# Attention stage: padded 128-row tiles, the new keys as a 17th page, a longer pipeline, and VectorE normalising the probabilities in place

## The chip, the core and the metric

One core of a Trainium2 chip runs the whole program. The engines are TensorE (PE; its weight loads are listed apart, as PEld), VectorE (DVE), ScalarE (ACT), GpSimd (POOL) and SyncE (SP, which here only issues DMAs). The metric is the device time of one execution in microseconds (us), lower is better. Three runs of the kernel before gave 1892.35, 1895.33 and 1897.6 us, so a median of 1895.33 us.

## The reference, cut to what matters

The program is a stack of four conditioned feed-forward layers on x of 32 batches x 32 tokens x 512. The change touches only the second layer's paged attention:

```python
q = _rope(_rmsnorm(q, q_norm_w), pos)      # 32 batches, 32 tokens, 32 heads of 128
k = _rope(_rmsnorm(k, k_norm_w), pos)      # 8 key/value heads
kc = k_cache[block_table].reshape(bsz, L, HK, D)     # L = 16 pages x 32 keys = 512
vc = v_cache[block_table].reshape(bsz, L, HK, D)
k_all = jnp.concatenate([kc, k], axis=1)             # 544 keys
v_all = jnp.concatenate([vc, v], axis=1)
scores = jnp.einsum('bqhd,bkhd->bhqk', q, k_all) * SCALE
scores = jnp.where(valid[:, None, None, :], scores, -1e+30)
probs = jax.nn.softmax(scores, axis=-1)
o = jnp.einsum('bhqk,bkhd->bqhd', probs, v_all)
```

Four query heads share one key/value head, so one batch and one key/value head give a block of 4 x 32 = 128 query rows against 544 keys.

## The kernel before, in words

The stages run one after another, each in a block of its own with one instruction stream per engine: the kernel of the convolution, the first feed-forward layer, the projections to queries, keys and values, the attention, the output projection, the experts, and the rest. Inside a block every engine runs its stream strictly in the written order, and waits only on semaphores (`wait_ge`). `x.sem_inc(gate, 1)` puts a small semaphore instruction of its own between a wait and the instruction behind it; it is used where that instruction reads a per-partition scalar that another instruction has just written.

The attention does 256 units: 32 batches x 8 key/value heads. A unit `n` has slot `s` (batch modulo 2) and head `h`; the first 16 and the last 16 units are written out, the 14 turns of 16 units between are a loop on each engine (`unit_steps`). For one unit:

- ACT rounds the 512 cached keys to the upper part `kh` (`high_parts`); DVE and POOL subtract it from the keys to get the lower part `kl` (`low_keys`: DVE 384 columns, POOL 128). The 128 query columns and the 32 new keys are split by DVE in four small instructions (`small_highs`, `small_lows`).
- PE multiplies queries and keys in three passes (`score`, through the helper at lines 114 to 116), 256 and then 288 columns, into `sc`.
- DVE adds the mask, scales and takes the maximum in one instruction with an accumulator read behind it (line 1315, "shift"), ACT takes the exponential with its sum (line 1248), DVE the reciprocal of the sum (line 1326), and POOL multiplies the 544 columns by it into `pn` (line 1203).
- PE transposes the 544 columns (`turn`, lines 1364 and 1365); ACT moves four of the tiles out (`move_main`), DVE the fifth, 32 rows (`move_new`).
- PE multiplies with the values (`mix`): eight half passes on 128-row tiles (line 1378) and two on a 32-row tile for the new values (line 1379). ACT moves the result out (`move_out`, line 1229).

In step `n` PE does score(n), mix(n-3), turn(n-1). DVE does shift(n), the lower keys of n+1, the reciprocal of n and the move of n-1; ACT does the move out of n-3 ahead of the exponential of n. SP loads a batch's keys (16 pages), queries and new values when the slot is free; POOL also issues the gathers of the value rows (line 1091), one in each of four units.

Of the kernel before, what the change touches and what calls it, by code (L numbers as in the profile page):

```python
# [21 lines left out]
P = 128  # L22
# [1035 lines left out]
class CacheLoads:  # L1058

    def __init__(self, nc, c, d, g):  # L1060
        self.nc, self.d, self.g = nc, d, g
        self.keys = [c.sb("a_kb0", [P, NPP, HK, PSIZE])]
        self.values = [c.sb("a_vb0", [P, VCH, HK * D])]
        self.rows = [c.sb(f"a_vidx{n}", [P, VCH], I32) for n in range(2)]
        self.k_in, self.v_in = ([c.sem(f"att_{x}{n}") for n in range(2)] for x in ("k_in", "v_in"))
        self.rows_taken, self.gate = c.sem("att_rows_taken"), c.sem("att_gate_pool")

    def second_slot(self, c):
        self.keys.append(c.sb("a_kb1", [P, NPP, HK, PSIZE]))
        self.values.append(c.sb("a_vb1", [P, VCH, HK * D]))  # L1070
# [24 lines left out]
def attention_phase(nc, d, g, cache):  # L1095


    G = REP * S
    assert G == P
    with ExitStack() as ctx:  # L1100
# [3 lines left out]
        qk = [c.sb(f"a_qk{n}", [P, GROUPS, G]) for n in range(2)]  # L1104
        vn = [c.sb(f"a_vn{n}", [S, HK * D]) for n in range(2)]
# [3 lines left out]
        sm, pr, pn = ([c.sb(f"a_{x}{n}", [P, KEYS]) for n in range(2)] for x in ("sm", "pr", "pn"))  # L1109
        ptm, ptn = [c.sb(f"a_ptm{n}", [P, VCH, G]) for n in range(4)], [c.sb(f"a_ptn{n}", [S, G]) for n in range(4)]  # L1110
        kh, kl = ([c.sb(f"a_k{x}{n}", [P, KEYS], F32R) for n in range(2)] for x in ("h", "l"))
        qh, ql = ([c.sb(f"a_q{x}{n}", [P, G], F32R) for n in range(2)] for x in ("h", "l"))
# [10 lines left out]
        small_high, small_low = c.sem("att_small_high"), c.sem("att_small_low")  # L1123
        high, low, low_g = (c.sem(f"att_{n}") for n in ("high", "low", "low_gpsimd"))
        NU = B * HK
        TURN = 2 * HK
        TOP = NPP // 4

        def unit_steps(eng, step):

            for u in range(TURN):
                step(u, u, 0, True)
            with eng.Fori(1, B // 2 - 1) as i:
                for u in range(TURN):
                    step(i * TURN + u, u, i, True)
            last = B // 2 - 1
            for u in range(TURN):
                step(last * TURN + u, u, last, u < TURN - 2)
# [9 lines left out]
        def final(n):  # L1148
            return isinstance(n, int) and n == NU - 1
# [5 lines left out]
        with nc.Block() as block:  # L1155
            @block.sync
            def _(sp):
                def load(b, s):
                    if not early(b, 1):

                        cache.load_keys(sp, b, s, None if early(b, 2) else lambda: sp.wait_ge(scored, (b - 1) * HK))
                    sp.dma_start(qk[s][:], g["qk_scr"][at(b)].rearrange("o p g r -> (o p) g r")).then_inc(qk_in[s], 16)
                    if not early(b, 2):
                        sp.wait_ge(mixed, (b - 1) * HK)
                    sp.dma_start(vn[s][:], g["v_scr"][bass.ds(b * S, S), :]).then_inc(vn_in[s], 16)
# [16 lines left out]
            def _(pool):  # L1182
                def low_keys(n, u, i):

                    v, slot, h = u % 2, u // HK, u % HK
                    pool.wait_ge(high, n + 1)
                    nc.gpsimd.tensor_tensor(pages(kl[v], 0, TOP), kb[slot][:, 0:TOP, h, :], f32(pages(kh[v], 0, TOP)), ALU.subtract).then_inc(low_g, 1)  # L1187

                def step(n, u, i, more):
                    v, h, s = u % 2, u % HK, u // HK  # L1190
                    if h == 3 and not early(n, HK) and not (isinstance(n, int) and n >= NU - HK):

                        if u < HK:
                            pool.wait_ge(mixed, i * TURN)
                            cache.take_rows(pool, i * 2 + 1, 1)
                        else:
                            pool.wait_ge(mixed, i * TURN + HK)
                            cache.take_rows(pool, i * 2 + 2, 0)
                    pool.wait_ge(inverse, n + 1)
                    if not early(n, 2):  # L1200
                        pool.wait_ge(turned, n - 1)
                    pool.sem_inc(cache.gate, 1)
                    nc.gpsimd.tensor_scalar(pn[v][:], pr[v][:], rc[:, v:v + 1], 1.0, ALU.mult, ALU.mult).then_inc(normed, 1)  # L1203
                    if more:
                        low_keys(*ahead(n, u, i, 2))
                    if 3 <= h < 3 + VCH and not early(n, HK) and not (isinstance(n, int) and n >= NU - HK):
                        cache.load_values(1 - s, h - 3)

                for n in range(2):
                    low_keys(n, n, 0)  # L1210
# [6 lines left out]
            def _(act):  # L1217
# [13 lines left out]
                def high_parts(n, u, i):  # L1231

                    v, slot, h = u % 2, u // HK, u % HK
                    if h == 0:
                        act.wait_ge(k_in[slot], (i + 1) * (16 * NPP))
                    if not early(n, 2):
                        act.wait_ge(scored, n - 1)
                    nc.scalar.activation(pages(kh[v], 0, NPP), kb[slot][:, :, h, :], ACT.Copy).then_inc(high, 1)  # L1238

                def step(n, u, i, more):  # L1240
                    if not early(n, 3):
                        w = (u - 3) % TURN
                        move_out(n - 3, w % 2, w // HK, w % HK)
                    act.wait_ge(shifted, n + 1)
                    if not early(n, 2):
                        act.wait_ge(normed, n - 1)
                    v = u % 2
                    nc.scalar.activation(pr[v][:], sm[v][:], ACT.Exp, bias=mx[:, v:v + 1], scale=-1.0,  # L1248
                                         accum_out=den[:, v:v + 1]).then_inc(exped, 1)
                    if not early(n, 1):  # L1250
                        move_main(n - 1, (u - 1) % 4)
                    if more:
                        high_parts(*ahead(n, u, i, 2))

                for n in range(2):
                    high_parts(n, n, 0)
                unit_steps(act, step)
                move_main(NU - 1, (NU - 1) % 4)
                for u in range(TURN - 3, TURN):
                    move_out(NU - TURN + u, u % 2, 1, u % HK)  # L1260

            @block.vector
            def _(dve):
                def move_new(n, q):
# [3 lines left out]
                    nc.vector.tensor_copy(ptn[q][:], tpn[:, q % 2, :]).then_inc(moved_n, 1)  # L1268
# [12 lines left out]
                def low_keys(n, u, i):  # L1281

                    v, slot, h = u % 2, u // HK, u % HK
# [3 lines left out]
                def queries_and_new(n, u, i):  # L1287
                    h, slot = u % HK, u // HK
                    return u % 2, qk[slot][:, h, :], qk[slot][:, HK + h // REP, (h % REP) * S:(h % REP + 1) * S]

                def small_highs(n, u, i):

                    v, queries, new = queries_and_new(n, u, i)
                    if u % HK == 0:
                        dve.wait_ge(qk_in[u // HK], (i + 1) * 16)
                    nc.vector.tensor_copy(qh[v][:], queries)
                    nc.vector.tensor_copy(kh[v][:, CACHE:KEYS], new).then_inc(small_high, 1)

                def small_lows(n, u, i):
# [842 lines left out]
```

## Time and profile before

| | |
|---|---|
| median of 3 runs | 1895.33 us (1892.35 to 1897.6) |
| profiled execution | 1901.29 us, span 1899.6 us |
| attention, first score matmul to the last move out | 629.25 to 1350.07 us of the span |
| busy share of the span | TensorE 89%, VectorE 64%, ScalarE 43%, GpSimd 42% |
| TensorE clock granted over the span | 0.958 of 2.4 GHz |

A row of the timeline gives start and duration in us, the engine, the line, the operation, output and input tiles (buffer numbers left out), how many instructions are merged, and in brackets the idle time ahead of it and what ended it. A row of grouped instructions gives busy us and the mean ns of one.

### The profile page before, as it was taken

How to read it: one execution, taken by the hardware profiler on the slowest of the kernel's cores; microseconds unless marked ns; L12 is line 12 of the kernel's file. 1: busy time of each engine (PE TensorE's matmuls, PEld its weight loads, DVE VectorE, ACT ScalarE, POOL GpSimd, SP SyncE). 2: the span in 40 equal slices, each digit the busy share in tenths (PEclk: the TensorE clock that was granted, in tenths of full speed). 3: DMA queues.
4: the chain of work that ended last, by engine and by line, in shares of the span. 5: the costliest groups of instructions: out<-in, count | busy, mean ns of one | idle time of the engine just before them, and what ended most of it. 6: DMA issues, size and time to landing. Idle time of an engine off the chain costs nothing. (4 is left out here: it accounts for less than half of the span.)

```text
span 1899.6 us, 35160 instructions
## 1 busy us (share of the span) xinstructions
PE 1697.2 (89%) x9858; PEld 1433.4 (75%) x9858; DVE 1216.2 (64%) x3717; ACT 814.6 (43%) x1772; POOL 797.9 (42%) x936
## 2 busy tenths in 40 slices
PE   0789895999999799999999999999699984769988
PEld 0778774888887698999999999989588852548767
DVE  7244534999991588878778888878345433744673
ACT  1111113554553577777777777777211122522110
POOL 1022124555661366666666666666232215641000
PEclk9899997999999899999999999999799996969999
DMA  3611064343343677777777777776254436930112
GB/s 105 201 49 62 28 205 136 125 128 124 125 128 112 202 237 243 245 252 255 250 257 236 244 244 253 253 245 207 82 158 151 141 140 246 344 118 0 67 44 94
DMA packets 217599, 319.99 MB, mean 168 GB/s; under 512 B 20195, under 2 KB 160131, under 8 KB 215236
## 3 DMA queue, kind: packets, MB, share of 16 engines
q1 hardware_dynamic: 196628, 244.02, 39.4%
q0 software_dynamic: 20912, 75.25, 12.3%
q8 instruction: 29, 0.48, 0.1%
q14 instruction: 30, 0.25, 0.0%
HBM read 265.11 MB, written 54.08 MB: 168 GB/s over the span
## 5 line engine op out<-in xcount | busy, mean ns | idle before, releaser
L1203 POOL TENSOR_SCALAR a_pn<-a_pr,a_rc 128x544 f32<-128x544 f32 x256 | 183.8, 718 | 248.0 <-DVE a_rc L1326 247.8
L1378 PE MATMUL a_oo<-a_ptm,a_vb 128*128 128x128 f32 x2048 | 270.3, 275 | 0.9 <-ACT a_ob L1229 0.9
L1378 PEld LDWEIGHTS a_oo<-a_ptm,a_vb 128*128 128x128 f32 x2048 | 253.5, 191 | 1.3 <-issue 1.2
L1248 ACT ACTIVATE a_pr<-a_sm,a_mx 128x544 f32<-128x544 f32 x256 | 189.7, 741 | 11.0 <-DVE a_mx L1315 10.9
L1315 DVE CUSTOM_DVE_ANT_0 a_sm<-a_sc,a_mask 128x544 f32<-128x544 f32 x256 | 182.8, 714 | 12.4 <-issue 7.4
L114 PE MATMUL a_sc<-a_kh,a_qh 128*128 128x256 f32 (+1 forms) x512 | 170.5, 333 | 13.2 <-DVE a_kl L1285 13.2
L1285 DVE TENSOR_TENSOR a_kl<-a_kb,a_kh 128x384 fp32r<-128x384 f32 x256 | 171.8, 671 | 0.0
L1364 PE MATMUL a_tpm<-ident_sb,a_pn 128*128 128x128 f32 x1024 | 169.0, 288 | 2.8 <-POOL a_pn L1203 2.8
L114 PE MATMUL q_acc<-q_wh,xh 128*128 128x512 f32 x384 | 159.4, 415 | 9.7 <-POOL q_wl L895 9.2
L1238 ACT ACTIVATE a_kh<-a_kb 128x512 fp32r<-128x512 f32 x256 | 160.2, 626 | 2.6 <-PEq L859 2.6
L1091 POOL DMA_INDIRECT a_vb<-in_v_rows,a_vidx x128 | 147.9, 1155 | 24.9 <-issue 20.6
L1229 ACT ACTIVATE a_ob<-a_oo 128x128 f32<-128x128 f32 x256 | 70.9, 277 | 197.7 <-PE a_oo L1379 197.7
L116 PE MATMUL q_acc<-q_wh,xl 128*128 128x512 f32 x384 | 153.1, 399 | 0.0
L115 PE MATMUL q_acc<-q_wl,xh 128*128 128x512 f32 x384 | 152.5, 397 | 0.0
L1223 ACT ACTIVATE a_ptm<-a_tpm 128x512 f32<-128x512 f32 x256 | 150.0, 586 | 2.6 <-PE a_tpn L1365 2.6
L905 POOL TENSOR_TENSOR q_qr<-q_qc,q_qs 128x512 f32<-128x512 f32 x80 | 103.3, 1291 | 107.4 <-PE q_tp L1042 76.9
L115 PE MATMUL a_sc<-a_kl,a_qh 128*128 128x256 f32 (+1 forms) x512 | 148.2, 289 | 0.0
L116 PE MATMUL a_sc<-a_kh,a_ql 128*128 128x256 f32 (+1 forms) x512 | 147.9, 289 | 0.0
L1364 PEld LDWEIGHTS a_tpm<-ident_sb,a_pn 128*128 128x128 f32 x1024 | 108.4, 142 | 34.2 <-POOL a_pn L1203 3.5
L1187 POOL TENSOR_TENSOR a_kl<-a_kb,a_kh 128x128 fp32r<-128x128 f32 x256 | 115.4, 451 | 34.8 <-ACT a_kh L1238 34.8
L1326 DVE RECIPROCAL a_rc<-a_den 128x1 f32<-128x1 f32 x256 | 42.0, 164 | 131.5 <-ACT a_pr L1248 131.5
L1379 PE MATMUL a_oo<-a_ptn,a_vn 32*128 32x128 f32 x512 | 124.1, 322 | 0.0
(294 smaller groups left out, 4013.4 us busy)
## 6 DMA issues: line engine op xcount, KB each, us to landing
a_kb<-in_kT_pages SPq DMA_DIRECT2D x512, 128.0 KB, 3.6
qk_scr<-q_st SPq DMA_DIRECT2D x80, 256.0 KB, 2.3
a_qk<-qk_scr SPq DMA_DIRECT2D x32, 640.0 KB, 6.6
gu_raw<-in_w_gu SPq DMA_DIRECT2D x33, 512.0 KB, 3.6
o_scr<-a_ob SPq DMA_DIRECT2D x32, 512.0 KB, 6.5
wo_o<-o_scr SPq DMA_DIRECT2D x8, 2048.0 KB, 8.5
e_raw<-in_w_e SPq DMA_DIRECT2D x30, 512.0 KB, 6.2
q_raw<-in_w_qkv SPq DMA_DIRECT2D x12, 1024.0 KB, 5.3
```

The costliest lines, as they stand in the source:

```text
L114: nc.tensor.matmul(out, w_hi, x_hi, start=start, stop=False)
L115: nc.tensor.matmul(out, w_hi, x_lo, start=False, stop=False)
L116: return nc.tensor.matmul(out, w_lo, x_hi, start=False, stop=stop)
L1091: self.nc.gpsimd.indirect_dma_start(self.values[s][:, j, :], None, self.d["v_rows"], bass.IndirectOffsetOnAxis(ap=self.rows[s][:, j:j + 1] ...
L1203: nc.gpsimd.tensor_scalar(pn[v][:], pr[v][:], rc[:, v:v + 1], 1.0, ALU.mult, ALU.mult).then_inc(normed, 1)
L1223: nc.scalar.activation(ptm[q][:], tpm[q % 2][:], ACT.Copy).then_inc(moved_m, 1)
L1238: nc.scalar.activation(pages(kh[v], 0, NPP), kb[slot][:, :, h, :], ACT.Copy).then_inc(high, 1)
L1248: nc.scalar.activation(pr[v][:], sm[v][:], ACT.Exp, bias=mx[:, v:v + 1], scale=-1.0, accum_out=den[:, v:v + 1]).then_inc(exped, 1)
L1285: nc.vector.tensor_tensor(pages(kl[v], TOP, NPP), kb[slot][:, TOP:, h, :], f32(pages(kh[v], TOP, NPP)), ALU.subtract).then_inc(low, 1)
L1315: nc.vector.tensor_tensor_reduce(out=sm[v][:], in0=sc[v][:, SCORES], in1=mask[s][:], scale=-ATT_SCALE, scalar=3e38, op0=ALU.add, op1=ALU.m ...
L1364: nc.tensor.transpose(tpm[v][:, j, :], pn[v][:, j * P:(j + 1) * P], g["ident"][:])
L1378: nc.tensor.matmul(oo[:, v, :], vb[s][:, j, h * D:(h + 1) * D], ptm[u % 4][:, j, :], start=j == 0, stop=False)
```

## The change

1. The new keys are loaded as a 17th page of the key tile, so that one ACT instruction makes all 544 upper parts and one DVE instruction all 544 lower parts. POOL's part (128 columns) and DVE's small instructions on the new keys go.
2. The queries of a whole batch (1024 columns) are split at once, by ACT (`high_queries`, in the unit with h = 2) and DVE (`low_queries`, h = 3), into tiles that lie in `xh`. The per-unit splits go.
3. The tiles of the new values `vn` and of the transposed new probabilities `ptn` have 128 rows; rows 32 to 127 are set to zero once (POOL and DVE). The last matmul of `mix` so has a 128-row tile.
4. DVE multiplies the exponentials by the reciprocal, in place in `pr` (four buffers), and waits for its own reciprocal; two `sem_inc` are new on this path. POOL only fetches row numbers and issues gathers, four in a row.
5. PE does score(n), mix(n-4), turn(n-2). `kh` and `kl` have four buffers; DVE makes the lower keys of n+2, ACT the upper keys of n+3. ACT takes the exponential first, then the move out of n-4.
6. SP loads the new keys and the queries ahead of the pages.

```diff
-        vn = [c.sb(f"a_vn{n}", [S, HK * D]) for n in range(2)]
+        vn = [c.sb(f"a_vn{n}", [P, HK * D]) for n in range(2)]
-        ptm, ptn = [c.sb(f"a_ptm{n}", [P, VCH, G]) for n in range(4)], [c.sb(f"a_ptn{n}", [S, G]) for n in range(4)]
+        ptm, ptn = [c.sb(f"a_ptm{n}", [P, VCH, G]) for n in range(4)], [c.sb(f"a_ptn{n}", [P, G]) for n in range(4)]
+        qh, ql = ([g["xh"][:, 2 * part + n, :] for n in range(2)] for part in range(2))
...
+        LOW_AHEAD, HIGH_AHEAD = 2, 3
+        TURN_LAG, MIX_LAG = 2, 4
...
                 def load(b, s):
+                    if not early(b, 2):
+                        sp.wait_ge(scored, (b - 1) * HK)
+                    sp.dma_start(kb[s][:, NPP].rearrange("p h k -> p (h k)"),
+                                 g["qk_scr"][at(b)].rearrange("o p g r -> (o p) (g r)")[:, HK * G:]).then_inc(qk_in[s], 16)
+                    sp.dma_start(qk[s][:], g["qk_scr"][at(b)].rearrange("o p g r -> (o p) (g r)")[:, 0:HK * G]).then_inc(qk_in[s], 16)
...
-                    pool.wait_ge(inverse, n + 1)
-                    if not early(n, 2):
-                        pool.wait_ge(turned, n - 1)
-                    pool.sem_inc(cache.gate, 1)
-                    nc.gpsimd.tensor_scalar(pn[v][:], pr[v][:], rc[:, v:v + 1], 1.0, ALU.mult, ALU.mult).then_inc(normed, 1)
...
+                def high_queries(b, s, i):
+
+                    act.wait_ge(qk_in[s], (i + 1) * 32)
+                    if not early(b, 2):
+                        act.wait_ge(scored, (b - 1) * HK)
+                    nc.scalar.activation(qh[s], qk[s][:], ACT.Copy).then_inc(q_high, 1)
...
-                    nc.vector.tensor_tensor(pages(kl[v], TOP, NPP), kb[slot][:, TOP:, h, :], f32(pages(kh[v], TOP, NPP)), ALU.subtract).then_inc(low, 1)
...
+                    nc.vector.tensor_tensor(pages(kl[v], 0, PAGES_ALL), kb[slot][:, :, h, :], f32(pages(kh[v], 0, PAGES_ALL)), ALU.subtract).then_inc(low, 1)
+
+                def low_queries(b, s):
+
+                    dve.wait_ge(q_high, b + 1)
+                    nc.vector.tensor_tensor(ql[s], qk[s][:], f32(qh[s]), ALU.subtract).then_inc(q_low, 1)
...
                     dve.wait_ge(exped, n + 1)
-                    if not early(n, 2):
-                        dve.wait_ge(normed, n - 1)
+                    dve.sem_inc(gate_dve, 1)
                     nc.vector.reciprocal(rc[:, v:v + 1], den[:, v:v + 1]).then_inc(inverse, 1)
-                    if more:
-                        small_lows(*ahead(n, u, i, 2))
-                    if not early(n, 1):
-                        move_new(n - 1, (u - 1) % 4)
+                    dve.wait_ge(inverse, n + 1)
+                    dve.sem_inc(gate_dve, 1)
+                    nc.vector.tensor_scalar(pr[u % 4][:], pr[u % 4][:], rc[:, v:v + 1], None, ALU.mult).then_inc(normed, 1)
+                    if not early(n, TURN_LAG):
+                        move_new(n - TURN_LAG, (u - TURN_LAG) % 4)
                     if next_batch and h == 4:
                         take_length(i * 2 + (s + 1), 1 - s)
-
+                    if next_batch and h == 3:
+                        low_queries(i * 2 + (s + 1), 1 - s)
```

How the instructions stand on DVE in one plain unit before (a row is line, operation, output and inputs, size and, in brackets, the semaphores that it waits for; the two rows at L1315 are the shift and its accumulator read):

```order
L1315 ISA a_sm,a_mx<-a_sc,a_mask 128x544 [waits att_scored,att_exped]
L1315 ISA a_mx 128x1
L1285 TENSOR_TENSOR a_kl<-a_kb,a_kh 128x384 [waits att_high]
L1296 CAST a_qh<-a_qk 128x128
L1297 CAST a_kh<-a_qk 128x32
L1326 RECIPROCAL a_rc<-a_den 128x1 [waits att_normed,att_exped]
L1302 TENSOR_TENSOR a_ql<-a_qk,a_qh 128x128 [waits att_small_high]
L1303 TENSOR_TENSOR a_kl<-a_qk,a_kh 128x32
L1268 COPY a_ptn<-a_tpn 32x128 [waits att_mixed,att_turned]
```

And the same place on DVE in the changed kernel, in the unit with h = 3, where the lower part of the next batch's queries (L1304) stands at the end:

```order
L1316 ISA a_sm,a_mx<-a_sc,a_mask 128x544 [waits att_scored,att_exped]
L1316 ISA a_mx 128x1
L1299 TENSOR_TENSOR a_kl<-a_kb,a_kh 128x544 [waits att_high]
L1324 RECIPROCAL a_rc<-a_den 128x1 [waits att_exped]
L1327 TENSOR_SCALAR a_pr<-a_pr,a_rc 128x544 [waits att_inverse]
L1282 COPY a_ptn<-a_tpn 32x128 [waits att_mixed,att_turned]
L1303 REGISTER_ALU
L1304 TENSOR_TENSOR xh<-a_qk,xh 128x1024 [waits att_q_high]
L1316 ISA a_sm,a_mx<-a_sc,a_mask 128x544 [waits att_scored,att_exped]
```

Four small instructions are gone; the multiplication L1327 has moved to DVE between the reciprocal and the move of the new tile, ahead of the next unit's shift.

On ACT in a plain unit before, from one unit's move out to its upper keys:

```order
L1229 ACTIVATE a_ob<-a_oo 128x128 [waits att_mixed]
L1248 ACTIVATE a_pr,a_den<-a_sm,a_mx 128x544 [waits att_normed,att_shifted]
L1223 ACTIVATE a_ptm<-a_tpm 128x512 [waits att_mixed,att_turned]
L1238 ACTIVATE a_kh<-a_kb 128x512 [waits att_scored]
```

And on ACT in the changed kernel, in the unit with h = 2:

```order
L1255 ACTIVATE a_pr,a_den<-a_sm,a_mx 128x544 [waits att_turned,att_inverse,att_shifted]
L1228 ACTIVATE a_ob<-a_oo 128x128 [waits att_mixed]
L1222 ACTIVATE a_ptm<-a_tpm 128x512 [waits att_mixed,att_turned]
L1238 ACTIVATE a_kh<-a_kb 128x544 [waits att_scored]
L1245 ACTIVATE xh<-a_qk 128x1024 [waits att_scored,att_qk_in1]
```

The exponential (L1248 before, L1255 now) has moved ahead of the move out, and the batch's queries (L1245) stand at the end of one unit in eight.

## Rows read from the trace of the kernel before

**Rows 1.** Busy time by stretch; the last three columns are granted clock, DMA share, GB/s.

```profile
629.00:650.00 21.00, 18.43 (x113) 15.93 (x114) 14.58 (x61) 11.62 (x28) 7.03 (x13) 0.79 0.53 188
1000.00:1100.00 100.00, 100.00 (x762) 90.44 (x761) 80.73 (x338) 72.81 (x182) 65.10 (x97) 1.00 0.76 247
```

**Rows 2.** Waits between 700 and 1300 us: total us, times, longest us.

```profile
DVE a_rc L1326 <- ACT a_pr L1248: 110.1, 214, 0.7
...
DVE a_sm L1315 <- issue: 5.1, 13, 0.4
PEld a_sc L114 <- DVE a_kl L1285: 3.5, 14, 0.5
```

**Rows 3.** Timeline of PE over one unit.

```profile
1002.06 0.36 PE L114 MATMUL a_sc<-a_kh,a_qh 128*128 128x256 f32 x1
...
1002.89 1.05 PE L1378 MATMUL a_oo<-a_ptm,a_vb 128*128 128x128 f32 x8
1003.88 0.48 PE L1379 MATMUL a_oo<-a_ptn,a_vn 32*128 32x128 f32 x2
1004.29 0.66 PE L1364 MATMUL a_tpm<-ident_sb,a_pn 128*128 128x128 f32 x4
...
1004.81 0.36 PE L114 MATMUL a_sc<-a_kh,a_qh 128*128 128x256 f32 x1
```

**Rows 4.** Timeline of DVE in a middle unit, with POOL at work beside it.

```profile
1008.60 0.27 DVE L1268 COPY a_ptn<-a_tpn 32x128 f32<-32x128 f32 x1
1008.80 0.70 DVE L1315 CUSTOM_DVE_ANT_0 a_sm<-a_sc,a_mask 128x544 f32<-128x544 f32 x1
1009.44 0.70 DVE L1285 TENSOR_TENSOR a_kl<-a_kb,a_kh 128x384 fp32r<-128x384 f32 x1
```

**Rows 5.** Timeline of the first unit, DVE and ACT.

```profile
627.33 0.23 DVE L1296 CAST a_qh<-a_qk 128x128 fp32r<-128x128 f32 x1 [4.69 <-DMA a_qk<-qk_scr]
...
628.64 0.55 DVE L1285 TENSOR_TENSOR a_kl<-a_kb,a_kh 128x384 fp32r<-128x384 f32 x1
...
631.17 0.72 DVE L1315 CUSTOM_DVE_ANT_0 a_sm<-a_sc,a_mask 128x544 f32<-128x544 f32 x1 [1.98 <-issue]
...
631.94 0.75 ACT L1248 ACTIVATE a_pr<-a_sm,a_mx 128x544 f32<-128x544 f32 x1 [7.68 <-DVE a_mx L1315]
...
632.82 0.16 DVE L1326 RECIPROCAL a_rc<-a_den 128x1 f32<-128x1 f32 x1 [0.21 <-ACT a_pr L1248]
```

**Rows 6.** Timeline of DVE: hand-overs from one DVE instruction to the next.

```profile
234.06 0.43 DVE L126 TENSOR_SCALAR rope<-rope 128x512 f32<-128x512 f32 x1
234.68 1.22 DVE L2005 TENSOR_REDUCE w_rows<-gu_raw 128x2 f32<-128x1024 f32 x1 [0.19 <-DVE rope L126]
```

**Rows 7.** The same at the start of the attention.

```profile
621.83 0.15 DVE L1271 COPY a_length<-lens 128x1 f32<-128x1 f32 x1 [44.59 <-PEq L859]
622.13 0.50 DVE L1279 TENSOR_SCALAR a_mask<-keyidx_sb,a_length 128x544 f32<-128x544 f32 x1
...
627.47 0.17 DVE L1297 CAST a_kh<-a_qk 128x32 fp32r<-128x32 f32 x1
627.68 0.29 DVE L1302 TENSOR_TENSOR a_ql<-a_qk,a_qh 128x128 fp32r<-128x128 f32 x1
```

**Rows 8.** Groups by shape, whole span: busy us, mean ns, idle ahead.

```profile
L1279 DVE TENSOR_SCALAR a_mask<-keyidx_sb,a_length 128x544 f32<-128x544 f32 x32 | 15.7, 491 | 0.1
L578 DVE TENSOR_TENSOR hl<-rope,hh 128x1024 fp32r<-128x1024 f32 x3 | 3.7, 1226 | 0.1
L795 ACT ACTIVATE xh<-resid 128x1024 fp32r<-128x1024 f32 x4 | 4.2, 1059 | 12.4 <-DVE resid L791 12.4
```

**Rows 9.** Timeline of the last move out of the attention.

```profile
1349.79 0.28 ACT L1229 ACTIVATE a_ob<-a_oo 128x128 f32<-128x128 f32 x1 [2.59 <-PE a_oo L1379]
```

**Rows 10.** Timeline of SP's queue: the issue of one batch's pages.

```profile
1005.98 8.27 SPq L1080 DMA_DIRECT2D a_kb<-in_kT_pages  x16
```

**Rows 11.** The page, part 6: DMA issues, KB each, median us to landing.

```profile
a_kb<-in_kT_pages SPq DMA_DIRECT2D x512, 128.0 KB, 3.6
```

More of the change, by code:

```diff
@@ L1098, in attention_phase @@
     G = REP * S
-    assert G == P
+    assert G == P and S == PSIZE
+    RING = 4
     with ExitStack() as ctx:
@@ L1146, in attention_phase, with exists @@
         SCORES = slice(FRONT, FRONT + KEYS)
[L1148 to L1149 removed]
+        def exists(n, by):
+            return not isinstance(n, int) or n + by < NU
         def ahead(n, u, i, by):
@@ L1182, in _, with step @@
             def _(pool):
[L1183 to L1191, printed above, removed]
+                def step(n, u, i):
+                    if u % HK == 0 and not early(n, HK) and exists(n, HK):
                         if u < HK:
@@ L1195, in step @@
                             cache.take_rows(pool, i * 2 + 1, 1)
+                            for j in range(VCH):
+                                cache.load_values(1, j)
                         else:
@@ L1255, in _ @@
-                for n in range(2):
-                    high_parts(n, n, 0)
+                        act.wait_ge(qk_in[slot], (i + 1) * 32)
+                    if not early(n, RING):
+                        act.wait_ge(scored, n - (RING - 1))
+                    nc.scalar.activation(pages(kh[v], 0, PAGES_ALL), kb[slot][:, :, h, :], ACT.Copy).then_inc(high, 1)
+                def high_queries(b, s, i):
[3 more added lines that the diff above has]
+                    nc.scalar.activation(qh[s], qk[s][:], ACT.Copy).then_inc(q_high, 1)
@@ new lines, in step @@
+                def step(n, u, i):
+                    s, h = u // HK, u % HK
+                    act.wait_ge(shifted, n + 1)
+                    v = u % 2
+                    if not early(n, 2):
+                        act.wait_ge(inverse, n - 1)
+                    if not early(n, 4):
+                        act.wait_ge(turned, n - 3)
+                    nc.scalar.activation(pr[u % 4][:], sm[v][:], ACT.Exp, bias=mx[:, v:v + 1], scale=-1.0,
+                                         accum_out=den[:, v:v + 1]).then_inc(exped, 1)
+                    if not early(n, MIX_LAG):
+                        w = (u - MIX_LAG) % TURN
+                        move_out(n - MIX_LAG, w % 2, w // HK, w % HK)
+                    if not early(n, TURN_LAG):
+                        move_main(n - TURN_LAG, (u - TURN_LAG) % 4)
+                    if exists(n, HIGH_AHEAD):
+                        high_keys(*ahead(n, u, i, HIGH_AHEAD))
+                    if h == 2 and exists(n, HK):
+                        high_queries(i * 2 + (s + 1), 1 - s, i + s)
```

148 lines of the change are left out of this document (62 added, 86 removed).

## Prediction

> **What bounds the kernel now.** I read first the busy time by stretch. In the middle of the attention PE is busy for 100.00 of 100 us at a granted clock of 1.00 (2.4 GHz), DVE for 80.73, ACT for 72.81, POOL for 65.10 [rows 1]. The waits of the 600 us in the middle say the same from the other side: DVE waited 110.1 us for ACT's exponential, 0.51 us in each of 214 units, while PE's weight loads waited 3.5 us in all for the lower keys [rows 2]. So PE's own instructions set the pace. Its timeline gives the price of a unit: from one first score at 1002.06 to the next at 1004.81, 2.75 us. In it the scores take 0.83 (to 1002.89), the eight value passes on 128-row tiles 0.99 (0.124 each), the two passes on the 32-row tile 0.41 (1003.88 to 1004.29), the transposes 0.52 [rows 3]. The last move out ends at 1350.07 (1349.79 + 0.28) [rows 9].
>
> **The change on PE.** The number of its instructions stays. The two passes on the 32-row tile cost 0.41 us where two of their neighbours on a 128-row tile cost 0.25 [rows 3]; 128 rows high they should cost what the neighbours do: -0.16, so 2.59 a unit. Alone that would be 256 x 0.16 = 41 us. The nearest bounds are nothing and this. The Trainium skill (TensorE: Matmul & The Clock Gate, Why this matters for your kernels) has it the other way: a single matmul with 32 rows takes as long as one with 128. By that rule the padding gains nothing and PE stays at 2.75. This case's row disagrees (0.205 against 0.124 us), and I go by the row.
>
> **The change on DVE.** Shift, reciprocal, normalisation and the move of the new tile of one unit now follow one another in DVE's stream, and the next unit's shift stands behind them. I add the chain up from one shift's start to the next:
> - Shift to exponential 0.77 (631.17 to 631.94), exponential to reciprocal 0.88 (to 632.82) [rows 5]. The lower keys lie in this wait: 384 columns take 0.55 with POOL idle [rows 5] (0.70 beside POOL [rows 4]) and 1024 take 1.226 [rows 8], 1.06 ns a column more, so 544 take 0.72. They start 0.64 after the shift [rows 4] and end at 1.36, before the reciprocal at 1.65: no cost. They would be late next if the exponential came 0.3 us sooner.
> - Reciprocal 0.16 [rows 5] and its hand-over. A DVE instruction that waits for its predecessor starts 0.04 after it (627.47 + 0.17, then 627.68). With a semaphore instruction in between it is 0.15 (621.83 + 0.15, then 622.13) [rows 7], and 0.19 in another stage [rows 6]. Such an instruction is new in two places: between exponential and reciprocal, and between reciprocal and normalisation. Each costs 0.11 (0.15 in the other stage; nothing as the lower bound, if the sequencer does it ahead). I take 0.11, as that pair comes from this block and has one wait, as here.
> - Normalisation: not in the trace on DVE. The nearest row is the mask, also 544 columns with a per-partition scalar and one input tile, 0.49 us [rows 8]; upper bound, the price of the two-input form, 0.72. I take 0.49, and the next instruction starts 0.08 before its end, as after the shift and the move of rows 4 (0.06 and 0.07): 0.41.
> - Move of the new tile 0.20 (1008.60 to 1008.80) [rows 4].
>
> Sum: 0.77 + 0.88 + 0.11 + 0.16 + 0.04 + 0.11 + 0.41 + 0.20 = 2.68 us, which nothing overlaps. What DVE loses (four small instructions a unit) lay outside this chain, and what POOL loses lay beside it.
>
> Once a batch come on top: the lower part of 1024 query columns behind h = 3, 1.226 - 0.08 = 1.15 [rows 8]; the length copy, 0.1; and ACT's upper part of the queries, 1.06 [rows 8]: ACT is busy for 2.00 us a unit (72.81 of 36.4 units [rows 1]), 0.03 more with 32 more columns, so with the queries 3.0 against 2.68, and the next exponential is 0.3 late. The mask still fits ahead of the reciprocal (0.64 + 0.64 + 0.41 = 1.69 of 1.76). 1.55 / 8 = 0.19. DVE needs **2.87 us a unit**, PE 2.59: the bound moves from PE to DVE, and PE's gain goes into waiting. The longer lag (mix of n-4, transposes of n-2) and the four buffers cover PE, but cannot shorten a chain on one engine.
>
> **Edges.** The first shift comes later: the queries are there at 627.33, then 1.06 on ACT, 1.15 and 0.72 on DVE give the first lower keys at 630.3; before they ended at 629.19 (628.64 + 0.55) [rows 5]. So the first shift moves from 631.17 to 632.3. Then 255 x 2.87 = 731.9. At the loop's turns DVE's shift waits 0.39 (5.1 us in 13 [rows 2]), 15 times, 6 us, which PE's work hid before. After the last shift: 2.56 to the normalised tile, 0.52 of transposes, two value products of 1.24 with 0.4 for the move out between them, 0.3 for the last, 6.3. End: 632.3 + 731.9 + 6 + 6.3 = 1376.5, against 1350.07: +26 us. The profiled execution would go from 1901.3 to 1928. It stood 6 us above the median of the three runs, so the median goes from 1895.3 to **1921 us**.
>
> **Moved DMAs.** SP issues the new keys and the queries first, then 16 pages in 8.27 us [rows 10], landing 3.6 later [rows 11]: 13 us after the batch's last score, for upper keys that are wanted 5 units and an exponential, 17 us, later. Hidden; beyond 4 us of delay the upper keys, then everything, would wait. POOL's gathers in a row start when the slot is free and have 9 units: hidden.
>
> **Rivals.**
> 1. *The hand-overs cost nothing* (the side of faster). Then DVE's plain chain is 2.46, under PE's 2.59, and PE sets the pace of plain units; DVE regains 0.13 a unit, 1.0 of the 1.55 us a batch. A unit costs between 2.65 and 2.78; at 2.70 the sum ends 43 us earlier: 1878. It decides below 0.06 us a hand-over, where the sum meets today's time. Against it: both pairs in rows 6 and 7. The Trainium skill (VectorE: DVE Perf Modes, The DRAIN you can't avoid) speaks for it: there a semaphore after each of eight copies cost nothing extra over one at the end. 0.20; of it 0.13 faster, 0.07 within the bound.
> 2. *PE stays the bound.* The buffers swallow the extras of a batch too, and 0.16 a unit is gained: 256 x 0.16 = 41, 1854. It needs rival 1 and a shift-to-reciprocal path shorter than rows 5. 0.12.
> 3. *The normalisation runs at the full price*, 0.72: +0.23 x 256 = 59 on top, 1980. For it: input and output are one tile. Against it: the mask row. 0.08.
> 4. *The padding gains nothing and the hand-overs are free*: PE 2.75, and the extras of a batch cost 0.05 a unit; 1904. If the padding gains nothing but the hand-overs cost 0.11, DVE sets the pace anyway and the forecast stands. That is where the skill's rule on 32 rows ends: 1921 by it and 1921 by the row. 0.06; half of it slower.
> 5. *Transfers come late* and add to the forecast. 0.04.
>
> **How the numbers follow.** Forecast 0.50, its own range 1908 (hand-overs of 0.08) to 1945 (0.15 each, and a little of a dearer normalisation). Slower by over 0.3% (5.7 us, about what a measurement of this kernel can tell from none): 0.50 + 0.08 + 0.03 + 0.04 = 0.65. Within: 0.07 + 0.03 = 0.10. Faster: 0.13 + 0.12 = 0.25. The range takes in the forecast and rivals 1 and 4, 1870 to 1948, and leaves out rivals 2 and 3 (0.20).
>
> **What the profile after would show.** Right: DVE nearly without idle time other than ahead of the reciprocal; PE idle some 0.2 us a unit, ahead of scores and released by DVE; 0.15 between reciprocal and normalisation; the value passes at 0.124 each and all 128 rows; first scores 2.87 apart on average, with a step of 1 to 1.5 us once in eight units. Wrong: PE still 100% busy (rivals 1, 2); the normalisation at 0.7 (3); a 0.2 us pass for the padded tile (4); ACT's upper keys ended by a DMA (5). With the clock at 0.79 in the first 21 us [rows 1] against 1.00 later, a PE with long gaps could also lose clock; gaps of 0.2 us a unit I count as harmless, and the granted clock of the stretch would show if not.

## The result: 1% slower, and the profile after

| | before | after |
|---|---|---|
| median us (4 runs each) | 1896.46 (1892.35 to 1897.76) | 1916.49 (1913.36 to 1918.19) |
| ratio, 95% interval | | 1.0107 [1.0085, 1.013] |
| profiled execution us | 1901.29 | 1918.19 |
| attention, first score to last move out | 720.8 | 742.0 (628.45 to 1370.42) |

The attention is 21.2 us longer in the profiled execution. What lies behind it is 3.4 us shorter (1899.6 - 1350.1 = 549.5 us of the span before, 1916.5 - 1370.4 = 546.1 now). The change does not touch it, and in the profiled executions of the eleven experiments below it takes 543.0 to 548.2 us, so 3.4 us is within what two executions differ by. The last move out, in the timeline of the kernel after, answers to [rows 9]:

```profile
1370.14 0.28 ACT L1228 ACTIVATE a_ob<-a_oo 128x128 f32<-128x128 f32 x1 [1.53 <-PE a_oo L1385]
```

Busy time by stretch of the kernel after, to be read against [rows 1]. PE was busy for 100.00 of 100 us in the middle; now it is for 92.49, at the same granted clock of 1.00. GpSimd went from 65.10 to 20.41:

```profile
1000.00:1100.00 100.00, 92.49 (x735) 84.99 (x734) 80.85 (x221) 75.06 (x181) 20.41 (x21) 1.00 0.73 236
```

The waits between 700 and 1300 us of the kernel after, against [rows 2] (total us, times, longest):

```profile
ACT a_pr L1255 <- DVE a_mx L1316: 139.8, 170, 1.8
PEld a_oo L1384 <- issue: 87.9, 196, 1.4
DVE a_rc L1324 <- ACT a_pr L1255: 79.2, 183, 0.6
PE a_oo L1384 <- ACT a_ob L1228: 43.1, 65, 1.2
```

DVE still waits for the exponential, 0.43 us each time, but no longer because PE holds the unit up. PE itself now waits, and it does so ahead of the value products (L1384); "issue" stands where the profile names nothing that was waited for. One unit on PE, against [rows 3]:

```profile
1006.89 0.36 PE L114 MATMUL a_sc<-a_kh,xh 128*128 128x256 f32 x1
...
1008.11 1.13 PE L1384 MATMUL a_oo<-a_ptm,a_vb 128*128 128x128 f32 x8 [0.23 <-ACT a_ob L1228]
...
1009.08 0.39 PE L1385 MATMUL a_oo<-a_ptn,a_vn 128*128 128x128 f32 x2
1009.30 0.60 PE L1370 MATMUL a_tpm<-ident_sb,a_pr 128*128 128x128 f32 x4
```

The padded tile's two passes take 0.22 us (1009.08 to 1009.30) instead of 0.41. DVE in the first two units, with ACT's exponential between, answers to [rows 5], [rows 4] and the hand-overs of [rows 7]:

```profile
630.50 0.72 DVE L1316 CUSTOM_DVE_ANT_0 a_sm<-a_sc,a_mask 128x544 f32<-128x544 f32 x1 [1.46 <-PE a_sc L116]
631.15 0.08 DVE L1316 DVE_READ_ACCUMULATOR2_ANT a_mx<- 128x1 f32 x1
631.15 0.72 DVE L1299 TENSOR_TENSOR a_kl<-a_kb,a_kh 128x544 fp32r<-128x544 f32 x1
...
631.26 0.75 ACT L1255 ACTIVATE a_pr<-a_sm,a_mx 128x544 f32<-128x544 f32 x1 [1.82 <-DVE a_mx L1316]
...
632.25 0.16 DVE L1324 RECIPROCAL a_rc<-a_den 128x1 f32<-128x1 f32 x1 [0.38 <-ACT a_pr L1255]
632.56 0.50 DVE L1327 TENSOR_SCALAR a_pr<-a_pr,a_rc 128x544 f32<-128x544 f32 x1
632.98 0.72 DVE L1316 CUSTOM_DVE_ANT_0 a_sm<-a_sc,a_mask 128x544 f32<-128x544 f32 x1
```

From shift to shift it is 2.48 us, without a move of the new tile yet; with its 0.20 this is the chain of 2.68. Further in, first scores stand at 1018.94, 1021.61, 1024.28: 2.67 apart. Once in eight units comes a step, on DVE:

```profile
1007.94 0.16 DVE L1324 RECIPROCAL a_rc<-a_den 128x1 f32<-128x1 f32 x1 [0.59 <-ACT a_pr L1255]
1008.25 0.50 DVE L1327 TENSOR_SCALAR a_pr<-a_pr,a_rc 128x544 f32<-128x544 f32 x1
1008.67 0.27 DVE L1282 COPY a_ptn<-a_tpn 32x128 f32<-32x128 f32 x1
1008.88 1.20 DVE L1304 TENSOR_TENSOR xh<-a_qk,xh 128x1024 fp32r<-128x1024 f32 x1
```

Groups by shape in the attention of the kernel after (busy us, mean ns | idle ahead), for the prices taken from [rows 8]:

```profile
L1299 DVE TENSOR_TENSOR a_kl<-a_kb,a_kh 128x544 fp32r<-128x544 f32 x255 | 180.6, 708 | 0.0
L1327 DVE TENSOR_SCALAR a_pr<-a_pr,a_rc 128x544 f32<-128x544 f32 x256 | 128.9, 503 | 38.4 <-DVE a_rc L1324 4.0
L1304 DVE TENSOR_TENSOR xh<-a_qk,xh 128x1024 fp32r<-128x1024 f32 x31 | 37.3, 1203 | 0.0
L1245 ACT ACTIVATE xh<-a_qk 128x1024 fp32r<-128x1024 f32 x31 | 32.8, 1056 | 0.0
```

### The profile page after: what moved, and what is told of

Its sections match the earlier page's. It is cut to its first block and busy times, and to the rows that moved or that the text cites. A ratio compares the mean times of both kernels' runs of the same rounds, so it can differ in the third digit from the quotient of the medians.

```text
span 1916.5 us, 33615 instructions
## 1 busy us (share of the span) xinstructions
PE 1664.2 (87%) x9858; PEld 1416.7 (74%) x9858; DVE 1242.9 (65%) x2985; ACT 847.8 (44%) x1804; POOL 504.1 (26%) x426
## 5 line engine op out<-in xcount | busy, mean ns | idle before, releaser
L1384 PE MATMUL a_oo<-a_ptm,a_vb 128*128 128x128 f32 x2048 | 289.6, 284 | 56.4 <-ACT a_ob L1228 50.5
L1384 PEld LDWEIGHTS a_oo<-a_ptm,a_vb 128*128 128x128 f32 x2048 | 248.1, 191 | 106.8 <-issue 105.4
L1255 ACT ACTIVATE a_pr<-a_sm,a_mx 128x544 f32<-128x544 f32 x256 | 191.8, 749 | 190.3 <-DVE a_mx L1316 176.7
L1299 DVE TENSOR_TENSOR a_kl<-a_kb,a_kh 128x544 fp32r<-128x544 f32 x256 | 181.3, 708 | 0.0
L114 PE MATMUL a_sc<-a_kh,xh 128*128 128x256 f32 (+1 forms) x512 | 170.1, 332 | 10.6 <-DVE a_kl L1299 10.6
L1238 ACT ACTIVATE a_kh<-a_kb 128x544 fp32r<-128x544 f32 x256 | 167.4, 655 | 0.0
L1370 PE MATMUL a_tpm<-ident_sb,a_pr 128*128 128x128 f32 x1024 | 154.5, 274 | 2.9 <-DVE a_ptn L1282 2.9
L1327 DVE TENSOR_SCALAR a_pr<-a_pr,a_rc 128x544 f32<-128x544 f32 x256 | 128.9, 503 | 38.4 <-DVE a_rc L1324 4.0
L1085 POOL COPY a_vidx<-vrow 128x4 int32 (+1 forms) x32 | 19.9, 621 | 503.2 <-PE a_oo L1385 503.2
L115 PE MATMUL a_sc<-a_kl,xh 128*128 128x256 f32 (+1 forms) x512 | 148.5, 290 | 0.0
L116 PE MATMUL a_sc<-a_kh,xh 128*128 128x256 f32 (+1 forms) x512 | 148.1, 289 | 0.0
L1370 PEld LDWEIGHTS a_tpm<-ident_sb,a_pr 128*128 128x128 f32 x1024 | 121.2, 142 | 3.2 <-DVE a_pr L1327 3.1
L114 PE MATMUL wo_acc<-slots_hi,wo_mh 128*128 128x512 f32 x256 | 102.3, 400 | 14.6 <-DVE wo_ml L1429 14.6
L114 PEld LDWEIGHTS a_sc<-a_kh,xh 128*128 128x128 f32 x512 | 98.0, 191 | 15.5 <-DVE a_kl L1299 11.5
```

The lines of the kernel that those rows point to most:

```text
L114: nc.tensor.matmul(out, w_hi, x_hi, start=start, stop=False)
L115: nc.tensor.matmul(out, w_hi, x_lo, start=False, stop=False)
L116: return nc.tensor.matmul(out, w_lo, x_hi, start=False, stop=stop)
L1238: nc.scalar.activation(pages(kh[v], 0, PAGES_ALL), kb[slot][:, :, h, :], ACT.Copy).then_inc(high, 1)
L1255: nc.scalar.activation(pr[u % 4][:], sm[v][:], ACT.Exp, bias=mx[:, v:v + 1], scale=-1.0, accum_out=den[:, v:v + 1]).then_inc(exped, 1)
L1299: nc.vector.tensor_tensor(pages(kl[v], 0, PAGES_ALL), kb[slot][:, :, h, :], f32(pages(kh[v], 0, PAGES_ALL)), ALU.subtract).then_inc(low, 1)
```

## The experiments

The theory: DVE's chain of shift, exponential, reciprocal, normalisation and move sets the pace. Each ratio is to the kernel before, timed on the same chip in the same session (its median was 1896.6 to 1896.9 in each of the three sessions). "Stage" is first score to end of the last move out, "unit" the step between first scores in plain units, those without the once-a-batch work.

| kernel | median us | ratio [95%] | unit | stage |
|---|---|---|---|---|
| padding alone, on before | 1860.32 | 0.981 [0.9794, 0.9827] | 2.52, 2.69 in turn | 685.0 |
| change, last passes on 32 rows | 1922.74 | 1.0138 [1.0121, 1.0155] | 2.75 | 748.0 |
| change, no sem_inc ahead of the reciprocal | 1895.24 | 0.999 [0.998, 1.0] | 2.56 | 719.0 |
| change, neither sem_inc | 1870.82 | 0.9863 [0.9839, 0.9887] | 2.44 | 694.8 |
| change, POOL normalises | 1842.25 | 0.9715 [0.969, 0.9741] | 2.42 | 668.2 |
| change, lags undone | 1914.84 | 1.0098 [1.0072, 1.0124] | 2.67 | 740.1 |
| normalise a unit late | 1844.79 | 0.9728 [0.9711, 0.9744] | 2.42 | 668.2 |
| late, lags undone | 1958.55 | 1.0332 [1.0311, 1.0353] | 2.95 | 784.1 |
| late, no sem_inc ahead of the reciprocal | 1838.04 | 0.9685 [0.966, 0.9711] | 2.42 | 661.7 |
| the same, queries in quarters | 1802.04 | 0.9497 [0.9472, 0.9521] | 2.42 | 628.9 |
| the same, last passes on 32 rows | 1883.60 | 0.9938 [0.9917, 0.9958] | 2.75 | 710.2 |

**Padding alone.** On the kernel before:

```diff
-                    sp.dma_start(vn[s][:], ...
+                    sp.dma_start(vn[s][0:S, :], ...      # vn, ptn: 128 rows, zeroed once
-                    nc.vector.tensor_copy(ptn[q][:], tpn[:, q % 2, :])
+                    nc.vector.tensor_copy(ptn[q][0:S, :], tpn[:, q % 2, :])
```

> The kernel before with one part of the change: the tiles of the new values and of the transposed new probabilities have 128 rows, zero below row 32, so the last two value passes run on a 128-row tile. If a pass on the 32-row tile really costs 0.205 us against 0.124 beside it, a unit falls from 2.75 to 2.59 us and the time by 256 x 0.16 = 41 us, to about 1855. If a 32-row pass costs what a 128-row one does, nothing changes: 1896. The two passes should start 0.124 us apart in the trace, and DVE's wait ahead of the reciprocal should shrink by what PE gains.

1860 us: 5 us above the 1855 that was expected, but the trace shows another sum. Its waits between 700 and 1300 us hold one that [rows 2] had at 3.5 us:

```profile
PEld a_sc L114 <- DVE a_kl L1290: 36.9, 118, 0.6
```

So PE gained more than 0.16 us a unit and gave part back waiting for DVE's lower keys. Where the rest came from is seen on the weight loads. First the kernel before, around the 32-row tile, then the version with padding and a late normalisation:

```profile
1006.62 0.29 PEld L1379 LDWEIGHTS a_oo<-a_ptn,a_vn 32*128 32x128 f32 x2
1006.62 0.48 PE L1379 MATMUL a_oo<-a_ptn,a_vn 32*128 32x128 f32 x2
1007.04 0.42 PEld L1364 LDWEIGHTS a_tpm<-ident_sb,a_pn 128*128 128x128 f32 x4
1007.04 0.66 PE L1364 MATMUL a_tpm<-ident_sb,a_pn 128*128 128x128 f32 x4
```

```profile
1006.26 0.36 PE L114 MATMUL a_sc<-a_kh,xh 128*128 128x256 f32 x1
...
1007.10 1.05 PE L1389 MATMUL a_oo<-a_ptm,a_vb 128*128 128x128 f32 x8
1007.88 0.30 PEld L1390 LDWEIGHTS a_oo<-a_ptn,a_vn 128*128 128x128 f32 x2
1007.99 0.39 PE L1390 MATMUL a_oo<-a_ptn,a_vn 128*128 128x128 f32 x2
...
1008.22 0.60 PE L1375 MATMUL a_tpm<-ident_sb,a_pr 128*128 128x128 f32 x4
...
1008.68 0.36 PE L114 MATMUL a_sc<-a_kh,xh 128*128 128x256 f32 x1
```

Between 128-row tiles the next weights start loading 0.11 us ahead of their matmul (1007.88, 1007.99). At the 32-row tile, and at the first transpose behind it, load and matmul start together. In the unit that is 0.89 against 0.98 for the eight passes, 0.23 against 0.41 for the two, 0.46 against 0.52 for the transposes: 0.33 us, and PE's own unit is 2.42, not 2.59. The eight passes themselves are no faster: seven steps between them are 0.11 us in both kernels, and what differs is the step from the last of them to the short tile. Before, it is 0.20 us:

```profile
1006.42 0.28 PE L1378 MATMUL a_oo<-a_ptm,a_vb 128*128 128x128 f32 x1
1006.62 0.37 PE L1379 MATMUL a_oo<-a_ptn,a_vn 32*128 32x128 f32 x1
```

With the padding it is 0.11 as well: the last of the eight starts at 1007.88, the padded tile's first at 1007.99.

**Last passes on 32 rows, rest of the change kept.**

```diff
-... vn[s][:, h * D:(h + 1) * D], ptn[u % 4][:], start=False, stop=True)
+... vn[s][0:S, h * D:(h + 1) * D], ptn[u % 4][0:S, :], start=False, stop=True)
```

> The changed kernel with its last two value passes back on 32 rows (the tiles stay 128 rows high). Theory: VectorE's chain sets the pace (2.87 us a unit), PE needs 2.59 and with this 2.75, still less: the time stays, 1916, at most 1922 since PE then absorbs less of the once-a-batch work. Rival: PE's work still counts in full: plus 41 us, 1957.

The median is 6.3 us above that of the whole change (all four runs lie above its four, though the intervals of the two ratios overlap), just past the theory's end, and the stage is 6 us longer. The theory had one thing wrong: DVE no longer sets the pace of plain units here. They are 2.75 us apart, PE's own time on the short tile, where DVE would do with 2.67. The long units of a batch give part of this back: they add 0.96 us to eight plain units, where they add 1.39 in the change. So in the change the padding is worth some 6 us. The same edit on the fastest version, where PE is the bound:

> The fastest version (late normalisation, queries in quarters), with the last two value passes on 32 rows in place of 128. There PE sets the pace of every unit, at 2.42 us. Theory (the 32-row tile costs PE 0.33 us a unit: in the kernel before, its two passes take 0.41 against 0.23, the eight passes ahead of it 0.98 against 0.89, the transposes behind it 0.52 against 0.46, as its weight loads and those behind it start with the matmul and not 0.11 us ahead of it): 2.75 a unit again, 256 x 0.33 = 84 us, 1880 to 1888 us. Rival (the 0.16 us of the forecast, the two passes against two neighbours in the kernel before): 41 us, 1840 to 1846 us. Rival (the rule that a matmul takes the same time with 32 rows as with 128): 1802 us.

It costs 81.6 us (1883.60 against 1802.04), 0.32 a unit, close to the theory's 84; the forecast's 0.16 a unit and no cost at all are both out. PE is busy throughout (700 to 1300 us):

```profile
700.00:1300.00 600.00, 600.00 (x4580) 544.76 (x4578) 506.08 (x1474) 500.61 (x1200) 146.25 (x139) 1.00 0.78 250
```

By the rule that one matmul takes the same time with 32 rows as with 128 (the Trainium skill, TensorE: Matmul & The Clock Gate, Why this matters for your kernels) this edit would cost nothing. For this pair, set between 128-row tiles, the runs say 0.32 us.

**The two semaphore instructions.** The first without the one, the second without either:

```diff
                     dve.wait_ge(exped, n + 1)
-                    dve.sem_inc(gate_dve, 1)
                     nc.vector.reciprocal(...)
                     dve.wait_ge(inverse, n + 1)
-                    dve.sem_inc(gate_dve, 1)         # second kernel only
                     nc.vector.tensor_scalar(pr[u % 4][:], ...)
```

> The changed kernel without the semaphore instruction ahead of the reciprocal (a plain wait, as the kernel before has it). Theory: the gap between the exponential's end and the reciprocal falls from 0.14 to 0.03 us, that lies on the chain, and the time falls by up to 256 x 0.11 = 28 us; since a plain unit then comes near PE's 2.59, I expect 20 to 28 us, 1889 to 1896. Rival (the hand-overs are free, something else sets the pace): 1916.

> The changed kernel without either new semaphore instruction, ahead of the reciprocal and ahead of the normalisation; both waits stay. Theory (each costs 0.11 us on DVE's chain): without the first the plain unit was 2.56, without both it is 2.45, still above PE's 2.42: 21 us less than the 1895 of the version without the first, and a little less as PE's slack is then gone: 1872 to 1880 us. Rival (the second hand-over is the write and read of the one reciprocal column, and not the semaphore instruction): 1895 us.

The first is worth 21.3 us, the second 24.4 us on top (1871, 1 us under the theory's 1872), with units of 2.56 and 2.44. DVE without either (reciprocal, then normalisation):

```profile
1003.91 0.17 DVE L1323 RECIPROCAL a_rc<-a_den 128x1 f32<-128x1 f32 x1 [0.27 <-ACT a_pr L1255]
1004.11 0.51 DVE L1325 TENSOR_SCALAR a_pr<-a_pr,a_rc 128x544 f32<-128x544 f32 x1
```

The wait alone costs 0.03 us (1004.08 to 1004.11), with the instruction 0.15 (632.41 to 632.56). The Trainium skill (VectorE: DVE Perf Modes, The DRAIN you can't avoid) measured no extra for a semaphore after each of eight copies. Here the increment is an instruction by itself between a wait and what depends on it, and it costs 0.12.

**POOL normalises again**, in place. With it POOL issues one gather a unit again and the reciprocals have four columns; all else is as in the change:

```diff
+                    pool.wait_ge(inverse, n + 1)
+                    pool.sem_inc(cache.gate, 1)
+                    nc.gpsimd.tensor_scalar(pr[u % 4][:], pr[u % 4][:], rc[:, u % 4:u % 4 + 1], 1.0, ALU.mult, ALU.mult).then_inc(normed, 1)
```

> The changed kernel with one part undone: POOL normalises, still in place, and issues one gather a unit in the units 4 to 7 of a batch, as its gathers now stand behind the normalisation; the reciprocals get four columns so that DVE need not wait for POOL. Everything else of the change stays, the semaphore instruction ahead of the reciprocal too. Theory (DVE's chain with the normalisation in it sets the pace): the chain loses 0.15 of hand-over and 0.41 of normalisation, 2.67 - 0.56 = 2.11 us, less than PE's plain unit of 2.42 in the kernel that normalises a unit late; PE sets the pace of plain units, and the extra work of a batch costs what it costs there: 1840 to 1855 us. Rival (POOL's old share was no help: its 0.72 us and its slowing of DVE's two-input instructions, 0.70 beside it against 0.55 alone, give the gain back): 1875 to 1900 us. Rival (what costs the change its time lies elsewhere, in the padded tiles, the one-piece queries or the transfers): 1916 us as it stands.

As the theory has it: the move to DVE makes the change slow, and costs 74 us. The rest of the change is worth 54 us against the kernel before. Padding alone was worth 36, so its other parts (new keys as a page, queries in one piece, longer pipeline, order on ACT and SP) add 18 together; no run parts these.

**Lags undone**: `TURN_LAG, MIX_LAG = 1, 3`.

> The changed kernel with the pipeline as short as before: transposes one unit behind the scores and value products three, where the change has two and four. Theory (the chain closes on DVE and ACT alone, and PE only follows with 0.25 us of idle time a unit): the tile normalised at the end of DVE's turn is transposed in the next 0.47 us while DVE shifts and ACT takes the exponential, so nothing gets later: 1912 to 1920 us. Rival (the longer lag covers the hand-overs between PE and ACT, and without it 0.1 to 0.3 us a unit appear ahead of the transposes or of the value products): 1942 to 1993 us.

No difference (1914.84 against 1916.49; PE busy for 92.49 of 100 us in both). The longer pipeline neither helps nor hurts here.

**Normalise a unit late.** Inside the wait for the exponential, where DVE idled:

```diff
                     nc.vector.tensor_tensor_reduce(out=sm[v][:], ...).then_inc(shifted, 1)
+                    if not early(n, 1):
+                        normalise(n - 1, (u - 1) % 4)    # the three lines taken out below, for the unit before
                     if exists(n, LOW_AHEAD):
                         low_keys(*ahead(n, u, i, LOW_AHEAD))
...
                     nc.vector.reciprocal(rc[:, v:v + 1], den[:, v:v + 1]).then_inc(inverse, 1)
-                    dve.wait_ge(inverse, n + 1)
-                    dve.sem_inc(gate_dve, 1)
-                    nc.vector.tensor_scalar(pr[u % 4][:], pr[u % 4][:], rc[:, v:v + 1], None, ALU.mult).then_inc(normed, 1)
```

> The changed kernel with VectorE normalising the unit before, between shift and lower keys, in the time in which it waits for the exponential anyway. Same instructions, other order. Theory: the chain loses the hand-over and the multiplication (0.56 us) and falls below PE's 2.59, PE sets the pace again with the padded passes: 50 to 60 us less than the changed kernel, 1856 to 1868, under the kernel before. First rival: what holds PE is ScalarE's move out, which stands behind the exponential (its trace names that releaser ahead of the value products); this order is untouched, so 1916 or a few us less. Second rival: VectorE is simply full (81% busy and its work is the same): 1916.

It is faster than expected by 11 us: the sum had PE at 2.59, and its units are 2.42 apart. The rival that blamed ACT's move out behind the exponential is out, as that order is untouched here. DVE does the same instructions as in the change, in another order, and 72 us go. The same without the semaphore instruction ahead of the reciprocal:

> The version that normalises one unit late, without the semaphore instruction ahead of the reciprocal: its two edits together, on top of the changed kernel. Theory (with the normalisation inside the wait for the exponential DVE is off the path in plain units, where PE runs 2.42 us without a wait; the 0.11 us counts only in the one or two units of a batch that DVE holds up, 32 batches): 0 to 7 us less than 1844.8, so 1838 to 1845 us. Rival (the hand-over is on the path in every unit here too, as it was in the changed kernel, where it gave back 21 us): 1820 to 1828 us.

It gives 6.8 us, at the theory's end and a third of what it gave in the change: DVE's chain no longer sets the pace of plain units.

And with the lags undone:

> The version that normalises one unit late (with its semaphore instruction ahead of the reciprocal), with the shorter pipeline: transposes one unit behind the scores and value products three. Theory (the longer lag, worth nothing in the changed kernel, is what the late normalisation leans on): the tile of the unit before is normalised 1.1 us after the scores end (0.64 of shift, 0.41 of normalisation and their hand-over), and PE comes to its transposes after ten value passes, 1.11 us; plain units have next to no slack, and in the two long units of a batch PE waits ahead of the transposes as well: 1850 to 1870 us. Rival (the slack is enough and the longer lag is worth nothing here either): 1841 to 1848 us.

Here theory and rival were both wrong: 1959 us is 89 past the theory's upper end. I had looked at one wait; it is a closed loop. The timeline of one plain unit:

```profile
1026.50 0.72 DVE L1321 CUSTOM_DVE_ANT_0 a_sm<-a_sc,a_mask 128x544 f32<-128x544 f32 x1 [0.57 <-PE a_sc L116]
...
1027.15 0.50 DVE L1304 TENSOR_SCALAR a_pr<-a_pr,a_rc 128x544 f32<-128x544 f32 x1
...
1027.70 0.66 PE L1375 MATMUL a_tpm<-ident_sb,a_pr 128*128 128x128 f32 x4 [0.31 <-DVE a_pr L1304]
...
1028.23 0.36 PE L114 MATMUL a_sc<-a_kh,xh 128*128 128x256 f32 x1
```

The next scores stand behind the transposes on PE: shift 0.65, normalisation 0.55, transposes 0.53, scores and the hand-over back to DVE 1.22, together 2.95 (scores and hand-over are what is left of the unit). The late normalisation needs the longer lag, which is worth 114 us there.

**Queries in quarters**, on the late version without the semaphore instruction:

```diff
-                    if h == 2 and exists(n, HK):
-                        high_queries(i * 2 + (s + 1), 1 - s, i + s)
+                    if 2 <= h < 6 and exists(n, HK):
+                        high_queries(i * 2 + (s + 1), 1 - s, i + s, h - 2)      # 256 of 1024 columns
...
-                    if next_batch and h == 5:
+                    if next_batch and 3 <= h < 7:
+                        low_queries(i * 2 + (s + 1), 1 - s, h - 3)              # ahead of the wait for exped
+                    if next_batch and h == 7:
                         make_mask(i * 2 + (s + 1), 1 - s)
```

> The version before it (late normalisation, no semaphore instruction ahead of the reciprocal) with the queries' upper and lower parts each in four pieces of 256 columns: upper parts in units 2 to 5 of a batch on ACT, lower parts in units 3 to 6 on DVE inside the wait for the exponential, the mask moved to unit 7. Theory (in a batch of the late-normalising version 20.52 us pass where eight plain units of 2.42 take 19.3; the 1.2 us come from two long instructions that hold the move out of ACT, and with it the next value product, past its slack of some 0.6 us; pieces of 0.3 us stay inside it): up to 32 x 1.2 = 38 us less than the version without pieces, 1804 to 1818 us. Rival (DVE and ACT, at 2.4 us a unit with a piece in it, are then as full as PE and wait for one another): 1825 to 1840 us. Rival (the steps come from the transfers of the next batch, not from the long instructions): no change, 1838 to 1845 us.

36 us less, 2 under the theory's range: the fastest kernel, 5% under the kernel before. The steps of 2.84 and 3.05 us that the version ahead of it has in each batch are gone. The edit does three things at once (pieces, the lower parts inside the wait for the exponential, the mask in another unit), and no run parts them. In its middle PE is busy for 99.85 of 100 us, at the same clock, with a unit of 2.42:

```profile
1000.00:1100.00 100.00, 99.85 (x865) 98.76 (x864) 93.14 (x277) 90.11 (x226) 24.85 (x25) 1.00 0.88 283
```

## Why the prediction was right, and where its steps missed

Forecast 1921 us, measured 1916.5: the mechanism held (PE's gain goes into waiting, a chain on DVE sets the pace), and so did most terms of the chain. PE's term did not.

- **DVE's chain, 2.68 us.** Measured 2.67. Its pieces are shift to exponential 0.76, exponential to reciprocal 0.99 with the hand-over (0.88 + 0.11 forecast), reciprocal to normalisation 0.31 (0.16 + 0.15), normalisation to the next instruction 0.42 (0.41), move 0.20. That this chain is the cause was shown three ways: POOL normalising, normalising late, and each hand-over taken out. Rival 3 (the normalisation at 0.72) fell, as it took 0.503.
- **The hand-overs, 0.11 each.** Shown (units 2.67, 2.56, 2.44). Rival 1, the world without them, was put at 1878, and the kernel without them took 1871. That the two are near is in part luck: rival 1 had PE at 2.59 setting the pace of plain units, where DVE still sets it, at 2.44 against PE's 2.42.
- **Per batch, 1.55 us.** Eight units from first score 1016.28 to 1039.03 take 22.75 us, and 22.75 - 8 x 2.67 = 1.39. The long steps are 2.87 (1029.63 to 1032.50, ACT's queries, +0.20 where 0.3 was forecast), 3.80 (to 1036.30, DVE's, +1.13) and 2.73. Per unit, turns of the loop included, (1359.64 - 628.45) / 255 = 2.867 came out where 2.87 and the turns apart had been forecast.
- **PE's unit, 2.59 us: the term that was mis-sized.** It is 2.42. The two passes were compared with the mean of their neighbours in [rows 3], 0.124. But that mean holds the 0.20 from the last neighbour to the short tile; the other steps are 0.11. And the first transposes are later for the short tile too (0.52 against 0.46). The forecast put 0.16 where 0.33 was to be had. It did not reach the result, since DVE set the pace; padding alone came out near its forecast only because DVE took the rest back, and rival 2's time was too high: with PE as the bound and the extras of a batch still there, POOL's version and the late one are at 1842 and 1845, below the 1854 at which rival 2 had swallowed them, and the version that swallows them is at 1802. Rival 4, a padding that gains nothing, is refuted wherever PE is the bound. Two of the prediction's figures do not follow from its own terms: rival 4 comes to 1908 (1895 + 256 x 0.05), not 1904, and hand-overs of 0.08 to 1906, not 1908. The forecast rests on neither.
- **PE's idle time.** The profile has 0.21 us a unit (7.5 us in 100, in which there are 35 units of 2.87), as forecast. That is luck in part: PE spends 2.87 us on what takes it 2.42 where it sets the pace, 0.45 more, and the profile counts some of its waiting as busy. (In a plain unit the value product starts 0.31 us after the last score pass, 1016.98 to 1017.29, against 0.13 in the late version, 1006.97 to 1007.10, and the idle time noted for it is 0.01.) The place was wrong: not ahead of the scores behind DVE, but ahead of the value products behind ACT's move out, which now stands behind the exponential in ACT's stream. The scores are ready before DVE comes to them, and PE meets DVE's chain one hand-over later, through ACT. The same coupling makes the long instructions of a batch felt in the late version, since a late shift delays the exponential, the move out and the value product: in the version with quarters the move out ends at 1006.45 and the value product starts at 1006.70, so 0.25 us lie between them and not the 0.6 that I had supposed. Of these the hand-over takes 0.14 wherever PE waits for it, so about 0.1 is to spare.
- **Edges.** The first shift came at 630.50, not 632.3: the queries, whose DMA is issued ahead of the pages, were there at 625.45. From first to last shift 730.9 us (737.9 forecast). The tail took 9.0 (last shift 1361.43 to 1370.42) and not 6.3: the last tile was normalised at 1363.98, as forecast, but PE came to its transposes only at 1366.32, for two value products of earlier units stand ahead of them. Together -1.8 - 7.0 + 2.7 = -6.1, against 1376.5. The parts so missed by up to 7 us and in part cancel; the -7.0 is the batch's extra (32 x 0.16 = 5) and the 0.01 of the unit (2.5). The median rose by 20.0 us where the profiled execution rose by 16.9, as the one profiled before stood 4.8 above its median and the one after 1.7.
- **Lower keys and transfers hidden.** So it was: the lower keys (0.708, forecast 0.72) end before the reciprocal, and no DMA is named in the waits.

## What to carry to other kernels

Moving work to an engine with idle time is not free if the work lands between two hand-overs that the engine closes a loop with; here the same instruction cost 74 us behind the reciprocal and 3 us inside the wait for the exponential (1916 and 1845 us, against 1842 with POOL). Ask of each idle microsecond what it waits for, and put the moved work there, with a pipeline one unit longer to pay for the lateness. Price a short tile together with the instructions on both its sides, and cut an instruction that comes once in eight units into pieces that fit the slack of one.

## What the runs showed of the hardware that was not expected

- Between a 128-row tile and a 32-row one, in either order, the next weights are not loaded early: steps of 0.20 us where 128-row tiles step by 0.11, and 0.33 us in a unit with one pair of passes on 32 rows.
- POOL's normalisation takes 0.72 us, but 1.76 where DVE's two-input subtraction over 1024 columns has just begun (all 28 times between 700 and 1300 us). In the version where POOL normalises:

```profile
1007.88 0.72 POOL L1207 TENSOR_SCALAR a_pr<-a_pr,a_rc 128x544 f32<-128x544 f32 x1 [1.82 <-DVE a_rc L1327]
...
1010.72 1.20 DVE L1307 TENSOR_TENSOR xh<-a_qk,xh 128x1024 fp32r<-128x1024 f32 x1
1010.76 1.76 POOL L1207 TENSOR_SCALAR a_pr<-a_pr,a_rc 128x544 f32<-128x544 f32 x1 [2.15 <-DVE a_rc L1327]
```

The 1.04 us more are nearly the subtraction's own time of 1.20. The Trainium skill (GPSIMD Engine Reference, Key points) names contention between POOL and VectorE instructions with two SBUF inputs; these rows agree.
